# Two-layer kernel, expert stage: 576-row blocks with a 64-row rest on column tiles, expert weights stored by piece, earlier bias rows and first transposed rows

## What was changed

Every expert gets 576 slots instead of 640. The first half of an expert has matmuls of 288 columns instead of 320; the second half has four blocks of 128 rows and a rest of 64 rows. The two 512-column halves of the rest are computed on the two column halves of the array, into partitions 0 to 63 and 64 to 127 of one PSUM bank, with bias rows laid out the same way (`b2c`) and a buffer and stores of their own (`osr`). The weights are stored in DRAM as [expert, piece, partition, 4096], in the order in which a ring buffer holds them. The bias rows of two experts are loaded before the first, and those of expert e+2 (and `b2c` of e+1) behind the stores of expert e. The transposing load of expert 0's rows waits for the scatter alone, no longer for the third step of the recurrence.

```diff
@@ -1473,8 +1473,9 @@
     return narrative
 
 
-CAP = 640
-NBLK = CAP // 128
+CAP = 576
+NFULL = CAP // 128
+REST = CAP - 128 * NFULL
 SLOTS = NE * CAP
 HALF = CAP // 2
 K0 = 3
@@ -1560,6 +1561,9 @@
 
     ring = [place(f"ring{i}", [128, 4096], BF16, ra + i * 8 * KB) for i in range(8)]
     hTe = place("hTe", [128, 16 * CAP], BF16, qa)
+    b2c = place("b2c", [128, 512], F32, qa + 60 * KB)
+    osr = place("osr", [128, 512], F32, qa + 18 * KB)
+    assert 32 * CAP <= 18 * KB and 16 * CAP <= 10 * KB
     b2b = [place(f"b2b{i}", [128, D], F32, qa + (20 + 4 * i) * KB) for i in range(2)]
     ost = [place(f"ost{i}", [128, D], F32, qa + (28 + 4 * i) * KB) for i in range(2)]
     xTe = [place(f"xTe{i}", [128, ND * CAP], BF16, qa + (46 - 10 * i) * KB)
@@ -1646,16 +1650,8 @@
             if k >= 8:
                 after(G, piece_free[k - 8])
             sem = p.rings[k % 8]
-            if i < 4:
-                d_ = ring[i][:].rearrange("p (j h) -> p j h", j=ND)
-                s_ = w1_h.ap()[e].rearrange("(j p) h -> p j h", p=128) \
-                    [:, :, i * 512:(i + 1) * 512]
-            else:
-                q = i - 4
-                d_ = ring[i][:].rearrange("p (j d) -> p j d", j=4)
-                s_ = w2_h.ap()[e].rearrange("(j p) d -> p j d", p=128) \
-                    [:, 4 * q:4 * q + 4, :]
-            piece_tok[k] = done_by(G.dma_start(out=d_, in_=s_), sem, 16)
+            s_ = w1_h.ap()[e, i] if i < 4 else w2_h.ap()[e, i - 4]
+            piece_tok[k] = done_by(G.dma_start(out=ring[i][:], in_=s_), sem, 16)
 
 
         ab_tok = {}
@@ -1931,14 +1927,30 @@
         b2_free = {}
 
         def load_b2(e):
-            after(Y, b2_free.get(e - 2), k_sc if e < 2 else None)
+            if e >= NE:
+                return
+            after(Y, b2_free.get(e - 2))
+            b2_ = b2_h.ap()[:, e * D:(e + 1) * D]
             k_b2[e] = done_by(Y.dma_start(
-                out=b2b[e % 2][:],
-                in_=b2_h.ap()[:, e * D:(e + 1) * D].partition_broadcast(128)),
-                p.b2s[e % 2], 16)
-
+                out=b2b[e % 2][:], in_=b2_.partition_broadcast(128)), p.b2s[e % 2], 16)
+
+        def load_b2c(e):
+            if e >= NE:
+                return
+            after(Y, b2_free.get(e - 1))
+            b2_ = b2_h.ap()[:, e * D:(e + 1) * D]
+            for half in range(2):
+                k_b2c[e] = done_by(Y.dma_start(
+                    out=b2c[64 * half:64 * half + 64, :],
+                    in_=b2_[:, 512 * half:512 * half + 512].partition_broadcast(64)),
+                    p.b2l0, 16)
+
+        k_b2c = {}
+        load_xT(0)
         after(Y, k_first)
-        load_xT(0)
+        load_b2(0)
+        load_b2(1)
+        load_b2c(0)
         after(G, k_first)
         for i in range(4):
             load_piece()
@@ -1946,9 +1958,9 @@
         k_mm2 = {}
         k_o = {}
         ost_n = [0]
+        k_r = {}
         for e in range(NE):
             load_xT(e + 1)
-            load_b2(e)
             after(T, k_xT[e])
             for hc in range(16):
                 b = (hc % 2) * 2
@@ -1978,7 +1990,7 @@
                 after(T, piece_tok[e * 8 + 4 + q])
             if e == NE - 1:
                 prep_abcd(K0, g2nd, extra=k_mm)
-            for blk in range(NBLK):
+            for blk in range(NFULL):
                 o_ = ost[ost_n[0] % 2]
                 k_o_free = k_o.get(ost_n[0] - 2)
                 for half in range(2):
@@ -2003,13 +2015,34 @@
                 k_o[ost_n[0]] = done_by(Y.dma_start(
                     out=os_h.ap()[s0:s0 + 128, :], in_=o_[:]), p.oss[ost_n[0] % 2], 16)
                 ost_n[0] += 1
+            b = 4 + (NFULL % 2) * 2
+            after(T, k_mm2.get(b))
+            for hc in range(16):
+                for half in range(2):
+                    inst = T.matmul(
+                        pq[b][64 * half:64 * half + 64, :],
+                        hTe[:, hc * CAP + 128 * NFULL:(hc + 1) * CAP],
+                        ring[4 + hc // 4][:, (hc % 4) * D + half * 512:
+                                          (hc % 4) * D + (half + 1) * 512],
+                        start=(hc == 0), stop=(hc == 15), tile_position=(0, 64 * half))
+            k_mm = done_by(inst, p.ted)
+            after(V, k_mm, k_b2c[e], *k_r.get(e - 1, ()))
+            k_mm2[b] = done_by(V.tensor_tensor(osr[:], pq[b][:], b2c[:], ALU.add),
+                               p.ved)
+            s0 = e * CAP + 128 * NFULL
+            after(Y, k_mm2[b])
+            k_r[e] = [done_by(Y.dma_start(
+                out=os_h.ap()[s0:s0 + REST, half * 512:(half + 1) * 512],
+                in_=osr[64 * half:64 * half + 64, :]), p.osr[half], 16) for half in range(2)]
             b2_free[e] = k_mm2[b]
+            load_b2(e + 2)
+            load_b2c(e + 1)
             for q in range(4):
                 piece_free[e * 8 + 4 + q] = k_mm
             for q in range(4):
                 load_piece()
         k_moe = k_mm
-        k_oall = [k_o[ost_n[0] - 2], k_o[ost_n[0] - 1]]
+        k_oall = [k_o[ost_n[0] - 2], k_o[ost_n[0] - 1], *k_r[NE - 1]]
 
 
         k_gy = {}
@@ -2225,10 +2258,14 @@
                        dtype=np.float32).reshape(1, D)),
         "gwT": np.ascontiguousarray(
             np.asarray(inputs["L1_ffn_gate_w"], dtype=np.float32).T),
-        "w1T": np.ascontiguousarray(
-            np.asarray(inputs["L1_ffn_w1"], dtype=np.float32).transpose(0, 2, 1)),
-        "w2T": np.ascontiguousarray(
-            np.asarray(inputs["L1_ffn_w2"], dtype=np.float32).transpose(0, 2, 1)),
+        "w1p": np.ascontiguousarray(
+            np.asarray(inputs["L1_ffn_w1"], dtype=np.float32)
+            .reshape(NE, 4, 512, ND, 128).transpose(0, 1, 4, 3, 2)
+            .reshape(NE, 4, 128, 4096)),
+        "w2p": np.ascontiguousarray(
+            np.asarray(inputs["L1_ffn_w2"], dtype=np.float32)
+            .reshape(NE, D, 4, 4, 128).transpose(0, 2, 4, 3, 1)
+            .reshape(NE, 4, 128, 4096)),
         "b1_act": np.ascontiguousarray(
             np.asarray(inputs["L1_ffn_b1"], dtype=np.float32)
             .reshape(8, 16, 128).transpose(2, 0, 1).reshape(128, 128)),
```

More of the change, by code:

```diff
@@ L93 @@
              "stx0", "stx1", "pod", "scs", "zfs"]
-SEM_GROUPS = {"rings": 8, "wfs": 3, "xts": 8, "xrs": 3, "b2s": 2, "oss": 2, "gas": 4,
+SEM_GROUPS = {"rings": 8, "osr": 2, "b2l": 1, "wfs": 3, "xts": 8, "xrs": 3, "b2s": 2, "oss": 2, "gas": 4,
               "fin": 4, "xld": 4, "xtr": 4, "rowl": 3, "qbo": 3, "wqk": 2,
@@ L1122, in make_l1_ffn @@
     gw_h = dram["gwT"]
-    w1_h = dram["w1T"]
-    w2_h = dram["w2T"]
+    w1_h = dram["w1p"]
+    w2_h = dram["w2p"]
     b1_h = dram["b1_act"]
@@ L1331, in narrative @@
                     [:, :, q * 512:(q + 1) * 512],
-                    in_=w1_h.ap()[e].rearrange("(j p) h -> p j h", p=128)
-                    [:, :, q * 512:(q + 1) * 512]).then_inc(sq.h, 16)
+                    in_=w1_h.ap()[e, q].rearrange("p (j h) -> p j h", j=ND)) \
+                    .then_inc(sq.h, 16)
                 w1qv.append((sq, sq.bump(16)))
@@ L1336, in narrative @@
                 p.gp.wait_ge(p.ted.h, te_b_done)
-            p.gp.dma_start(out=w2e[:].rearrange("p (j d) -> p j d", j=NHC2),
-                           in_=w2_h.ap()[e].rearrange("(j p) d -> p j d", p=128)) \
+            p.gp.dma_start(out=w2e[:].rearrange("p (q n) -> p q n", q=4),
+                           in_=w2_h.ap()[e].rearrange("q p n -> p q n")) \
                 .then_inc(sw2.h, 16)
@@ L2136 @@
     ("outb_row", [1, D]), ("normw_row", [1, D]), ("normw2_row", [1, D]),
-    ("gwT", [D, NE]), ("w1T", [NE, D, MOE_H]), ("w2T", [NE, MOE_H, D]),
+    ("gwT", [D, NE]), ("w1p", [NE, 4, 128, 4096]), ("w2p", [NE, 4, 128, 4096]),
     ("b1_act", [128, 128]), ("b2_row", [1, NE * D]),
```

## The program it belongs to

```python
def _L1_ffn_ref(x, norm_weight, gate_w, w1, b1, w2, b2):     # TOP_K = 2, 8 experts, HIDDEN = 2048
    t = x * jax.lax.rsqrt(jnp.mean(x * x, axis=-1, keepdims=True) + RMS_EPS) * norm_weight
    tokens = t.reshape(-1, D)
    gate_scores, expert_idx = jax.lax.top_k(tokens @ gate_w.T, TOP_K)
    routing_weights = jax.nn.softmax(gate_scores, axis=-1)
    combine = jnp.zeros((T, E), tokens.dtype).at[jnp.arange(T)[:, None], expert_idx].add(routing_weights)
    def body(acc, params):
        W1, B1, W2, B2, c = params
        h = jax.nn.gelu(tokens @ W1.T + B1, approximate=False)
        o = h @ W2.T + B2
        return (acc + c[:, None] * o, None)
...
    # --- layer 1 (recurrent) ---
    xn = _layernorm(x, axis=-1)
    s = _L1_attn_ref(xn, ...)
    g = _silu(_L1_ffn_ref(xn, ...))
    x = x + s * g
```

## The kernel as it stood

| Kernel before | us |
|---|---|
| median of 3 runs | 2502.14 |
| lowest, highest | 2501.27, 2545.72 |
| the profiled execution | 2501.17 |
| its span, slowest core (7) | 2499.5 |
| spans of the 8 cores | 2438.9 to 2499.5 |
| expert stage in that span (first w1 matmul to last w2 matmul) | about 1528.6 to 2196.7 |
| busy: TensorE, VectorE, ScalarE, GpSimd | 76%, 45%, 32%, 11% |

### Profiler output for the unedited kernel

How to read it: one execution, slowest core, us unless ns; L and a number is a source line. 1 busy time by engine, 2 the same in 40 slices (tenths; PEclk the granted TensorE clock), 3 DMA queues, 4 the chain that set the end, 5 groups by cost and what they waited for, 6 DMA issues and landing times.

```text
span 2499.5 us, 32220 instructions; the slowest of 8 cores (2438.9 to 2499.5 us)
## 1 busy us (share of the span) xinstructions
PE 1894.3 (76%) x10048; PEld 918.9 (37%) x10048; DVE 1134.2 (45%) x1589; ACT 798.6 (32%) x1056; POOL 283.3 (11%) x268
## 2 busy tenths in 40 slices
PE   2599999987588888898602685978977977967868
PEld 0244444433233433343202233535534543533322
DVE  3457777778466666666424330100110010137735
ACT  1557777777222222222114121102201210213422
POOL 1200000000000000000034500001100100015524
PEclk9799999999798989999855897989988988988989
DMA  6644556549433323332296518589779878647546
GB/s 149 160 111 115 129 121 127 120 112 200 103 88 91 88 70 95 87 72 69 57 286 130 198 23 143 115 154 157 139 140 167 137 144 149 144 135 235 168 114 207
DMA packets 315749, 328.10 MB, mean 131 GB/s; under 512 B 200384, under 2 KB 249792, under 8 KB 314944
## 3 DMA queue, kind: packets, MB, share of 16 engines
q1 hardware_dynamic: 254112, 214.67, 33.5%
q0 software_dynamic: 60752, 100.81, 23.2%
q10 hardware_dynamic: 720, 10.49, 1.3%
HBM read 283.05 MB, written 70.78 MB: 142 GB/s over the span
## 4 chain that ended last, share of the span: by engine, by line
PE 40%; DVE 16%; DMA 14%; SPq 12%; issue 7%; ACT 6%; DVEq 3%; POOL 1%; another core or an unknown queue 1%; ACTq 0%; POOLq 0%
SPq L1926 10%; PE psum L1988 8%; PE psum L1873 7%; PE psum L527 5%; DMA e_b2b<-b_row 4%; PE psum L416 4%; PE psum L501 3%; PE psum L1961 3%; DVE a_qb L361 3%; PE psum L751 2%; PE psum L2107 2%; DVE a_bm L342 2%; DMA e_xt<-x 2%; DVE a_hh L742 2%; DVE a_hh L349 2%
## 5 line engine op out<-in xcount | busy, mean ns | idle before, releaser
L1988 PE MATMUL psum<-e_ring,e_hTe 128*128 128x512 bf16 x1280 | 292.8, 392 | 94.4 <-DVE e_ost L1998 80.9
L734 PE MATMUL psum<-a_wgu,a_xqT 128*128 128x512 bf16 (+1 forms) x1536 | 316.1, 365 | 41.6 <-issue 28.1
L1998 DVE TENSOR_TENSOR e_ost<-psum,e_b2b 128x512 f32<-128x512 f32 x80 | 53.4, 689 | 608.3 <-DMA e_b2b<-b_row 373.5
L514 ACT ACTIVATE a_ex<-psum 128x1024 bf16<-128x1024 f32 (+1 forms) x320 | 282.2, 896 | 131.2 <-PE psum L507 70.5
L1961 PE MATMUL psum<-e_xTe,e_ring 128*128 128x320 bf16 x2048 | 282.4, 301 | 39.1 <-DMA e_xTe<-xs 39.1
L1971 ACT ACTIVATE e_hTe<-psum,e_b1s 128x640 bf16<-128x640 f32 x128 | 101.7, 794 | 525.6 <-PE psum L1961 525.5
L751 PE MATMUL psum<-a_wdT,a_hqT 128*128 128x512 bf16 x704 | 187.7, 431 | 85.6 <-DMA a_hqT<-a_qb 85.6
L1961 PEld LDWEIGHTS psum<-e_xTe,e_ring 128*128 128x128 bf16 x2048 | 201.4, 98 | 120.2 <-issue 39.6
L734 PEld LDWEIGHTS psum<-a_wgu,a_xqT 128*128 128x128 bf16 x1536 | 150.5, 99 | 202.3 <-issue 54.1
L1988 PEld LDWEIGHTS psum<-e_ring,e_hTe 128*128 128x128 bf16 x1280 | 127.6, 100 | 258.4 <-issue 118.7
L416 PE MATMUL psum<-a_xnT,a_wqk 128*128 128x512 bf16 x512 | 149.7, 394 | 67.0 <-DMA a_xnT<-a_xnb 67.0
(11 more groups left out here) (166 smaller groups left out, 2215.8 us busy)
## 6 DMA issues: line engine op xcount, KB each, us to landing
e_ring<-w1T POOLq DMA_DIRECT2D x32, 1024.0 KB, 33.1
e_ring<-w2T POOLq DMA_DIRECT2D x32, 1024.0 KB, 23.2
a_row<-wgu SPq DMA_DIRECT2D x44, 512.0 KB, 4.3
os<-e_ost SPq DMA_DIRECT2D x40, 512.0 KB, 3.2
e_xt<-x SPq DMA_DIRECT2D x32, 512.0 KB, 8.0
a_row<-wd_flat SPq DMA_DIRECT2D x22, 512.0 KB, 4.5
xs<-e_zero ACTq DMA_DIRECT2D x5, 2048.0 KB, 30.8
e_wfq<-wabcd_t SPq DMA_DIRECT2D x20, 512.0 KB
```

Of the source, the lines that this page charges most:

```text
L514: k_ex[n] = done_by(A.activation(pair(ex[n % 3], c, 512, 2, w), pair(pq[2 * (n % 2)], c, 512, 2, w), AF.Exp), p.sed)
L734: inst = T.matmul(pq[b + gu][:, 0:hw], xqT[t % 2][:, j * 128:(j + 1) * 128], wgu[:, o + j * hw:o + (j + 1) * hw], start=(j == 0), stop=(j ...
L1988: inst = T.matmul(pq[b][:], hTe[:, hc * CAP + blk * 128: hc * CAP + (blk + 1) * 128], ring[4 + hc // 4][:, (hc % 4) * D + half * 512: (hc ...
```

## On the chip

Change in run time: -5.5%.

| | before | changed kernel |
|---|---|---|
| median of 10 runs, us | 2516.56 | 2365.91 |
| lowest | 2491.78 | 2361.78 |
| the profiled execution | 2501.17 | 2369.4 |
| its span, slowest core (7 in both) | 2499.5 | 2367.8 |
| spans of the 8 cores | 2438.9 to 2499.5 | 2312.5 to 2367.8 |

The ratio is 0.9452, with a 95% interval of 0.9415 to 0.9489: the changed kernel is 5.5% faster, 137 us of 2502.

A forecast was written before the change was run, and what follows sets the result against it. Expert stage bound by the load-issue and bias-row chain, then TensorE at 65 to 68 us and DMA, for a period of about 72. Savings of 84, 14 and 34 us make 132: 2502 becomes 2370 us, range 2325 to 2420.

The forecast's parts named there:

- a sum of 132 us: Whole kernel: 84 us from six middle experts, 14 from first and last, 34 from the first transposed rows; 2502 becomes 2370.
- The bias wait costs 14 us in each middle expert: Middle experts: bias rows wait behind the transposing load's issue, leaving TensorE 14 us idle; early bias rows take that wait away.
- The sum's term, 14 us saved in each middle expert: Expert stage: six middle experts save 14 us each, 84 us of the forecast total.
- Fewer slots cut TensorE's work to 65 to 68 us: Each expert with 576 slots: first half 32.8 us, second 28.5 plus 7.1 for short-row matmuls, half that if column tiles overlap.
- The transposing load falls to 39 us of issue, and stays under TensorE's time: SyncE's queue in each middle expert: issue falls from 43.25 to about 39 us, below TensorE's 65 to 68.
- Weights in whole pieces arrive sooner, for a period of 72 us: Weights' DMA: larger runs should bring each expert's eight megabytes in time for about 72 us.
- 79 us of full DMA engines as the next limit: Expert stage: two DMA queues took 64.1% and 23.8% of 90 us; if weights still hold 79, near 2412 us.
- The first transposed rows come out of the chain, 34 us: Before the first expert: those rows, 36.99 us in the chain, move under the third recurrence step, saving 34 us.
- where 98 was forecast: Expert stage: 84 us saved in the six middle experts and 14 in the first and last.
- The forecast's way to a slower time: Routing: over 576 choices for some expert makes that core also run the dense layer, passing 4000 us; chance of slower 0.06.

## Looking back

### Why the forecast was right, and where its steps were not

The forecast was 2370 us, from a sum of 132 us; the kernel took 2365.91, a ratio of 0.9452. The main cause of the gain is that the wait for the bias rows left the chain of the middle experts. Moving those loads two experts ahead, and nothing else, gave 0.9732 (0.9656 to 0.9807) and took 72.4 us off the experts' stretch (650.4 to 578.0, mean of the cores). With only those loads put back late in the changed kernel, the stretch grew from 545.5 to 630.1 us. The whole change took 104.9 us off it.

Point by point:

- **The bias wait costs 14 us in each middle expert.** Right for the core it was read from: its TensorE waited 80.9 us in six experts for VectorE to free a bank. The mean of the eight cores is 65.5 us: two cores stand at 80.9 and 84.9, six at 54.8 to 63.7. The slowest core showed the mechanism and overstated its size for most others. The sum's term, 14 us saved in each middle expert, came out larger: the slowest core's period went from 87.2 to 68.3 us, 18.9 less.
- **Fewer slots cut TensorE's work to 65 to 68 us.** Right in what it rests on, and a little less came out: 62.9 us where no wait stood between. In the changed kernel one expert's matmuls took 31.48 us for the first half and 27.79 us for the four blocks. The 32 short-row matmuls took 3.59 us where they began without a wait, 112 ns each; a full one took 217 ns (34.71 us for 160 of them). So the two column halves of the array did work at the same time. The Trainium skill ("TensorE: Matmul & The Clock Gate", Part 3: Packing small matmuls — row/col tiling) says that small matmuls, each with a tile position of its own, run concurrently in the same array; this trace agrees, by that 112 against 217 ns. With 640 slots and all else changed, the experts' stretch took 573.6 us, so the blocks are worth 28.1 us. Even with the bias rows late they gave 34.9 us: 665.0 us with the weights by piece alone, 630.1 with the blocks and the early first rows beside them. There they shorten the load's issue (56.0 to 50.1 us) and the matmuls behind it.
- **The transposing load falls to 39 us of issue, and stays under TensorE's time.** This step failed. Its issue rose to 54.5 us (mean of the cores), and it is in the chain of every middle expert of the slowest core. What the forecast left out is what follows it: a store of 3.8 us, without which no buffer is free, and the rest's matmuls, 5.3 us, make 68.8 us from one load to the next. The runs show the cause: it is the weights' new layout. With only the layout put back it was 41.9 us; with only the layout changed it rose from 40.7 to 56.0 us. The load's landing moved by 2.0 and 2.4 us only. So the longer issue cost little by itself: what stands behind the load in the queue had waited for its landing before as well (the last part tells that in numbers).
- **Weights in whole pieces arrive sooner, for a period of 72 us.** They do arrive sooner: with only the layout put back w1 lands in 36.1 us and w2 in 22.5, with the pieces in 28.8 and 19.9 (medians, mean of the cores). The period was 68.3 us on the slowest core, not 72. But it was not the layout that made it: without it the period was 69.0. The layout saved 6.4 us in the experts' stretch (551.9 to 545.5) and cost 11.7 us before it (133.0 to 144.7). The kernel without it was timed twice, at a ratio near 0.945 like the full change, so no gain or loss of the layout is shown beside the other parts. On its own it made the kernel slower, 1.0065 (1.0024 to 1.0106).
- **79 us of full DMA engines as the next limit.** This was sized wrongly, and the forecast had half seen it, as it said that part of this is packets waiting for each other. The share of packets' time was taken as work. Without the layout the same two queues showed 81.3% and 28.1% at a period of 69 us, over 100% together.
- **The first transposed rows come out of the chain, 34 us.** Right: TensorE's idle time before the first expert went from 35.2 to 42.6 us on the various cores to none in the trace, and the stretch of the recurrence fell by 38.2 us on average.
- **What the sum left out.** The routing stretch ahead of the recurrence became 9.6 us longer, by 23.6 us on core 7 (128.3 to 151.9). The first four pieces of w1 load there beside x and the zero fill of the slots, and VectorE's longest wait for a tile of x grew from 7.9 to 9.9 us on the eight cores to 13.0 to 15.2. That the layout is the cause is shown: alone it made this stretch 11.1 us longer. In the five kernels with the pieces its mean was 144.3 to 146.4 us; in the three without them (the one before among them) it was 133.0 to 135.1.

The sum thus came out through errors of opposite sign, and that it came out so near is in part luck. The expert stage gave 104.9 us on average where 98 was forecast, and the first rows 38.2 where it was 34; 9.6 us were lost in a place that the forecast did not look at. On core 7 the errors are larger and cancel too: -125.4, -29.4 and +23.6 us.

The forecast's way to a slower time, an expert with more than 576 rows and the dense form behind it, did not come: the spans of all eight cores end at 2312.5 to 2367.8 us.

What stays open is what holds the middle period at 68 to 70 us. TensorE is busy some 64 to 66 us of it. In the changed kernel the last wait was the queue and a store on the slowest core, and w2's arrival as much on four others; without the pieces it was w2's arrival; with the stores of the blocks started by ScalarE it was the transposed rows. All three are DMA, at a share of 0.93 to 1.11, and no run here took bytes of the weights away to see whether the rest of TensorE's idle time goes.

### What to carry to other kernels

A small load that stands behind a large one in the same queue waits for the large one, not for its own bytes: here the bias rows landed 60.3 us after the issue of the transposing load began, and the load itself took 58.8. Issue the small one a round earlier, before looking at bytes or matmuls. Before the layout of one stream is made coarser, look at what shares the engines with it, there and in other stages, and run the layout alone: with the layout alone w1 landed in 24.2 us instead of 30.4 (medians, mean of the cores), and the kernel got 0.65% slower. The share of time that packets take can't be read as work that a shorter period must hold, and the wait of the slowest core is not the wait of all.

### What the runs showed of the hardware

Larger packets in one queue keep another queue's issue busy for longer. The weights' queue moved 50.3 MB in six experts in 6912 packets with the pieces, and 50.2 MB in 37,491 without (7.3 and 1.3 KB each). The issue of the transposing load beside it took 54.5 us against 41.9 us, with the same rows and a period within 1 us. The load itself landed only 2.0 us later, in 56.7 against 54.7 us. The loads of x beside the first pieces did come later: the stretch with them took 144.7 against 133.0 us. The Trainium skill ("DMA: Bandwidth & Descriptors", the part on queues, rings and completion order) says that each DMA engine takes turns between queues by the packet, a whole packet at a time. By that, a queue of small packets would get less of the engines beside a queue of large ones. The loads of x agree with it, the landing of the transposing load hardly. The turns themselves are not seen in any trace here.

What stands behind the transposing load in SyncE's queue lands just after it, however the time divides into issue and flight. Before the change the issue took 43.25 us and the bias rows another 17.02, 60.3 in all; with the weights by piece alone it was 55.16 and 4.31, 59.5 in all. The load landed in 58.8 and 57.7 us on these cores. With the pieces the queue is held nearly until the load has landed: 54.5 of 56.6 us on core 7, against 43.0 of 58.8 us before the change. The load for the first expert of the changed kernel had the DMA engines to itself (their share was 0.97 in its 8 us and 0.39 in the 20 us around it); it held the queue for 5.67 us and landed in 7.8 us.

In the recurrence before the experts, three cores of every profiled execution lost some 20 to 35 us that the others did not (111.5 to 115.7 us on cores 4, 5 and 7 of the changed kernel, 85.6 to 90.7 on the rest). ScalarE and VectorE waited there for something that the trace calls only remote, up to 27.7 us at a time in the changed kernel and 33.2 in the kernel before. It happens before and after the change, and its cause is open.
